# A fused AdaLN attention and mixture-of-experts kernel: one VectorE addition moved ahead of a multiplication, and GpSimd's splits in 256-column pieces

**Profiler page.** One profiled execution on the slowest core, in us unless ns is written; L12 is line 12 of the kernel. 1 busy time (PEld: TensorE's weight loads), 2 busy tenths in 40 slices (PEclk: granted clock), 3 DMA queues, 4 the chain that ended last, 5 costly groups with the idle time before them and its releaser, 6 DMA issues.

```text
span 901.2 us, 18091 instructions
## 1 busy us (share of the span) xinstructions
PE 879.4 (98%) x6022; PEld 808.6 (90%) x6022; DVE 623.0 (69%) x1453; ACT 506.3 (56%) x1475; POOL 370.4 (41%) x358
## 2 busy tenths in 40 slices
PE   7999999999999999999999999999998999999997
PEld 6899999999999999999988878888888899999886
DVE  5757676666667566656566656985778877777788
ACT  3645464645555454646454546665565767677722
POOL 3159991606007025031070044477756444444400
PEclk9999999999999999999999999999999999999999
DMA  6999999201010010012000120053937344447392
GB/s 198 348 311 295 309 297 300 77 2 54 1 54 1 2 54 1 1 54 94 1 24 25 63 94 24 22 176 129 350 123 267 101 132 126 126 125 249 122 289 94
DMA packets 81289, 115.26 MB, mean 128 GB/s; under 512 B 6953, under 2 KB 69806, under 8 KB 80944
## 3 DMA queue, kind: packets, MB, share of 16 engines
q1 hardware_dynamic: 38144, 55.80, 19.3%
q10 hardware_dynamic: 36192, 41.12, 16.3%
q0 software_dynamic: 6864, 17.19, 5.3%
HBM read 54.35 MB, written 59.60 MB: 126 GB/s over the span
## 4 chain that ended last, share of the span: by engine, by line
PE 77%; DVE 10%; ACT 4%; issue 4%; POOL 3%; DMA 1%; SPq 1%; DVEq 0%; ACTq 0%; POOLq 0%
PE bank L1689 32%; PE bank L1773 12%; PE bank L2166 7%; PE bank L1848 6%; PE bank L1827 5%; PE bank L2182 3%; PE bank L1836 3%; POOL hs L731 3%; PE bank L2186 2%; PE bank L2147 2%; PE bank L2122 1%; DVE hid_area L1114 1%; PE bank L2173 1%; PE bank L2174 1%; DVE work L1175 1%
## 5 line engine op out<-in xcount | busy, mean ns | idle before, releaser
L1114 DVE TENSOR_TENSOR hid_area<-bank,hid_area 112x128 fp32r<-112x128 f32 (+3 forms) x321 | 136.2, 425 | 79.5 <-ACT hid_area L833 31.1
L813 ACT ACTIVATE work<-bank,bqk_sb 128x256 f32<-128x256 f32 x192 | 78.3, 485 | 83.0 <-PE bank L1773 81.1
L746 POOL DMA_INDIRECT ys<-y_ring,dest x79 | 80.2, 1015 | 87.0 <-ACT y_ring L1021 81.5
L458 POOL TENSOR_TENSOR arena_a<-raw,fixed 128x512 fp32r<-128x512 f32 x21 | 23.6, 1126 | 208.5 <-DMA bv_sb<-in_bv 208.5
L1689 PE MATMUL bank<-arena_a,tok_area 128*128 128x256 f32 x768 | 107.4, 289 | 0.0
L2166 PE MATMUL bank<-wE,hid_area 128*128 x474 | 96.5, 339 | 4.1 <-DVE hid_area L1114 4.0
L1689 PE MATMUL bank<-hid_area,x_area 128*128 128x512 f32 x384 | 100.4, 400 | 0.0
L1689 PEld LDWEIGHTS bank<-arena_a,tok_area 128*128 128x128 f32 x768 | 95.8, 190 | 0.0
L2166 PEld LDWEIGHTS bank<-wE,hid_area 128*128 128x128 f32 x474 | 75.2, 190 | 6.8 <-issue 6.4
L1689 PEld LDWEIGHTS bank<-hid_area,x_area 128*128 128x128 f32 x384 | 68.2, 189 | 12.5 <-DVE hid_area L1114 0.5
L1206 DVE TENSOR_TENSOR work<-bank,bv_sb 128x512 f32<-128x512 f32 x64 | 44.2, 691 | 48.1 <-PE bank L1689 44.9
(11 more groups left out here) (218 smaller groups left out, 2042.9 us busy)
## 6 DMA issues: line engine op xcount, KB each, us to landing
hs<-h_even ACTq DMA_DIRECT2D x1, 36448.0 KB, 145.2
work<-hs SPq DMA_DIRECT2D x79, 134.0 KB, 2.2
we_raw<-in_we SPq DMA_DIRECT2D x16, 608.0 KB, 8.1
y_all<-ys SPq DMA_DIRECT2D x8, 1024.0 KB, 10.9
raw<-in_wqkv SPq DMA_DIRECT2D x8, 768.0 KB, 5.2
work<-in_x SPq DMA_DIRECT2D x4, 512.0 KB, 5.4
acc<-h_even SPq DMA_DIRECT2D x1, 2048.0 KB, 18.7
raw<-in_w SPq DMA_DIRECT2D x2, 1024.0 KB, 5.8
```

Source lines behind the costliest of these rows:

```text
L746: pool.indirect_dma_start(out=ys, out_offset=bass.IndirectOffsetOnAxis(ap=dest[:, i:i + 1], axis=0), in_=y_blk[i % Y_RING], in_offset=None ...
L813: last = nc.scalar.activation(qk_parts[:, j % 2, h, half, x], both_of(of)[:, x], ACT.Identity, bias=bqk_sb[:, r, HG * x + h:HG * x + h + 1])
L1114: return nc.vector.tensor_tensor(target, whole, high.bitcast(f32), ALU.subtract)
```

**Timings so far.**

- median of 3 runs: 902.01 us (900.31 to 902.41)
- profiled execution: 902.97 us, span 901.2 us, granted TensorE clock 0.998
- busy: TensorE, VectorE, ScalarE, GpSimd: 879.4, 623.0, 506.3, 370.4 us
- chain that ended last: TensorE 77%, VectorE 10%, ScalarE 4%, GpSimd 3%
- one unit with seven products: about 15.1 us
- VectorE's multiplication with the inverse sums, 64 times: shortest 691, median 693, longest 1786 ns
- GpSimd's high half, most of 512 columns, then of 768: 1.04, 1.47 us
- GpSimd's low half, most of 512 columns, then of 768: 1.29, 1.84 us

**Computes.**

```python
x1 = _ln(x) * (1.0 + scale1) + shift1
qkv = (x1 @ qkv_w + qkv_b).reshape(Bc, Tc, 3, H, DH)
q, k, v = (qkv[:, :, 0], qkv[:, :, 1], qkv[:, :, 2])
attn = jnp.einsum('bthd,bshd->bhts', q, k) * DH ** (-0.5)
attn = jax.nn.softmax(attn, axis=-1)
attn_out = jnp.einsum('bhts,bshd->bthd', attn, v).reshape(Bc, Tc, INNER)
attn_out = attn_out @ out_w + out_b
...
```

**Modification.** In `tail`, VectorE's addition of product 5 goes ahead of the second multiplication with the inverse sums (`normal(it, j, base, 1)`); the addition of product 6 stays behind it. Apart from that, GpSimd makes its halves (of weights, of sums of weights and of token differences) in pieces of 256 columns, where they had 512; the counts of its own semaphore follow. The additions and subtractions in `combined`, ahead of the splits, are not changed, and neither are the splits of the shared expert and the experts.

```diff
-        PIECE = 512
+        PIECE = 256
...
             def split_blocks(halves, whole, done, own):
 
                 hi, lo = halves
                 for k in range(KD):
-                    pool.tensor_tensor(hi[:, k], whole[:, k], ones[:, 0:1].to_broadcast([P, N]), ALU.mult)\
-                        .then_inc(s_pool_step, 1)
-                    pool.wait_ge(s_pool_step, own + k + 1)
-                    last = pool.tensor_tensor(lo[:, k], whole[:, k], hi[:, k].bitcast(f32), ALU.subtract)
+                    for first in range(0, N, PIECE):
+                        part = slice(first, first + PIECE)
+                        own += 1
+                        pool.tensor_tensor(hi[:, k, part], whole[:, k, part], ones[:, 0:1].to_broadcast([P, PIECE]), ALU.mult)\
+                            .then_inc(s_pool_step, 1)
+                        pool.wait_ge(s_pool_step, own)
+                        last = pool.tensor_tensor(lo[:, k, part], whole[:, k, part], hi[:, k, part].bitcast(f32), ALU.subtract)
                 last.then_inc(done, 1)
-                return own + KD
+                return own
...
             def tail(it, j, base, more):
+                if more and seven(it, j + 1):
+                    add_part(it, j + 1, 5, SUMS_OF, 3, 1, 1)
                 normal(it, j, base, 1)
                 if more and seven(it, j + 1):
-                    add_part(it, j + 1, 5, SUMS_OF, 3, 1, 1)
                     add_part(it, j + 1, 6, PLAIN_OF, 2, 0, 1)
```

More of the change, by code:

```diff
@@ L647, in _ @@
                     split(pool, wo_hl[:, 0], raw_o[0], s_wo_split, own + 1)
-                    own += 1
+                    own += 2
             def split_blocks(halves, whole, done, own):
@@ L697, in _ @@
                 split(pool, wqkv_hl[:, r], raw_qkv[r], s_wqkv_split, own + 1)
-                own += 3
+                own += 6
                 if hp < NHG - 1:
@@ L714, in _ @@
             pool.wait_ge(s_w2_loaded, 16)
-            split(pool, w2_hl, raw_w2, s_w12_split, own + 5)
-            own += 8
+            split(pool, w2_hl, raw_w2, s_w12_split, own + 9)
+            own += 16
             def split_shared(first, last, own):
```

**After the run.** Change in run time: -0.55%.

The changed kernel took 898.26 us (median of 20 runs, 895.57 to 901.48), the kernel before 902.88 us in 20 runs (899.54 to 907.19). The ratio is 0.9945, 95% interval 0.9933 to 0.9957: about 5.0 us or 0.55% faster. The profiled execution took 899.09 us, its span is 897.2 us.

A forecast was written before the change was run, and what follows sets the result against it. TensorE was taken to bound the attention; 902.0 - 1.9 (waits) + 0.3 (GpSimd's additional instructions) = about 900.5, set at 900.9 us since part of the waits may move to the turning; range 898.7 to 903.2 us.

The forecast's parts named there:

- an undisturbed unit gains nothing: Attention units without waits: a unit of about 15.1 us keeps its length, and TensorE gains nothing there.
- The sum: Ordinary unit: first addition about 426.73 to 427.37, multiplication through near 428.25 before the turning at 428.75, second addition near 428.9.
- where the gain would be: Units where GpSimd stretches the multiplication to 1.0 to 1.8 us from 0.69: seventh product stops waiting, shorter instructions reduce stretching.
- the size of that gain: Attention waits on VectorE: about half of 3.8 us comes off, entered as 1.9 us.
- that price of the waits: TensorE's waits for VectorE: 2.0 us in three places for additions, 1.8 us in two for multiplied exponentials.
- the half behind it: Of TensorE's 3.8 us of waits for VectorE, about half was taken off.
- the price: GpSimd before the first token difference: seven pairs grow about 0.4 us each, difference near 84.0, used at 84.19; 0.3 us allowed.
- The rival on the slow side: 256-column halves cost 762 ns, pairs grow 0.8 us, differences over 2 us late; about 905 us; slower by over 0.3%: 0.13.
- the feared lateness of the turning: Contended units, in the slow-side case: the multiplication now comes late for its turning; time about 905 us with late differences.

**Why the prediction was right about the place and wrong about the size.**

A unit here is one of the 32 steps of the attention loop, counted from 0. In units 3 to 26 TensorE makes the seven products for the next unit, and such a unit takes 15.11 us where nothing holds it up. The turning is TensorE's transposing of the multiplied exponentials.

**The cause of the 5 us.** VectorE's multiplication with the inverse sums has both its inputs in SBUF, the on-chip memory that GpSimd works on, and none in PSUM, the banks of TensorE's results. When it starts while GpSimd is in an instruction, it is held until that one is over: all 23 multiplications of the kernel before that took over 0.85 us in the attention end 0.546 to 0.551 us after the GpSimd instruction under way at their start, and all 25 of the kernel after 0.545 to 0.550 us. VectorE's additions and subtractions of the same size with an input in PSUM were never held (0.674 to 0.693 us in the kernel before, with GpSimd at work or not). In eight of the units with seven products this hold, in units 6 and 8 also that of the small negation ahead of the exponentials, ran over the slack, 5.91 us together; the change left about 0.8 us of it. In unit 16 the two multiplications went from 1.78 and 1.71 us to 0.96 and 0.93 us, the addition of product 5 no longer stood behind the second, and the unit went from 16.30 to 15.11 us. With GpSimd's splits and sums of the weights left out from the fourth pair of heads on, and the loads of the weights still running, units 8 to 26, which had held 4.89 us of it, all took 15.11 us: nothing but GpSimd's instructions makes the excess there. The Trainium skill, SBUF — State Buffer, section "SBUF: two separate sides", states that a VectorE instruction with two SBUF inputs and a GpSimd instruction that reads SBUF exclude each other, the first to start keeping the shared ports for its whole length. The trace agrees: a held multiplication, 0.69 us alone, ends 0.55 us past the end of GpSimd's instruction.

**Right: an undisturbed unit gains nothing.** The sum said that the addition, the multiplication and the second addition would still each be in time in their new order. They are (multiplication through at 424.63, needed at 425.16), and such a unit takes 15.11 us in both kernels.

**Right: where the gain would be,** in the units in which GpSimd stretches the multiplication, by the seventh product no longer waiting and by shorter holds.

**Wrong: the size of that gain.** The prediction took all that TensorE waits for VectorE as 2.0 us for the additions of products and 1.8 us for the multiplied exponentials, 3.8 us, and half of it, 1.9 us, as gain, less 0.3 us for GpSimd's additional work; about 5.0 us came. The step that failed is that price of the waits, and the half behind it. The 3.8 us were waits of the matmul rows alone, and a matmul shows only what is left of a wait after its weight load: the 0.83 us that the seventh product's load waited in unit 16 appear as 0.65 us at the matmul, the 0.48 us of the turning as 0.06 us. The 2.0 us lie in units 12, 16 and 20, but the 1.8 us lie in the first and the last unit (1.1 and 0.7 us), in none of those that make seven products; the last one's 0.7 us is there after the change too. The weight loads of the seven-product units waited 3.35 us for the addition of product 5, 2.03 us for the first multiplied half and 0.85 us for ScalarE's copies, 6.2 us, which agrees with the 5.91 us by which the units were too long. And not half but 5.1 of 5.9 us came back. From the 902.9 us of the kernel before that gives 897.8 us, close to the measured 898.3; the predicted 900.9 us and the low end of 898.7 were both too high.

**Nearly right: the price.** The prediction had each of seven pairs of halves ahead of the first token difference grow by 0.4 us, the difference come just in time, and 0.3 us go for it. A pair of halves of 512 columns did become 0.4 us longer (0.61 us for a high half of 256 columns, 0.74 us for an undisturbed low one), GpSimd took 2.9 us more up to there, and TensorE's load came 0.42 us late, once. With the short pieces alone it did not come late, so what of this TensorE sees varies with when GpSimd begins. The rival on the slow side, halves of 762 ns each (0.7 us more a pair by that figure, where the prediction says 0.8) and token differences over 2 us late, didn't come. Neither did the feared lateness of the turning: between 150 and 440 us the weight loads of the changed kernel have no wait.

**Which half did it.** Either is enough for most of it. With the addition moved alone the kernel took 899.2 us (ratio 0.9949, 0.9930 to 0.9968) and the units had 3.5 us less: the held second multiplication no longer stands ahead of the seventh product, and it starts later, when GpSimd's subtraction is nearly over; the first multiplication stays held (1.78 us). With the short pieces alone it took 898.3 us (0.9943, 0.9921 to 0.9966) and 4.4 us less: both multiplications are held for less. With both, 5.1 us less. The times of the three are not told apart by their intervals, and two profiles of the unedited kernel differ by 0.6 us over these units, so the step from 4.4 to 5.1 us is not shown either.

**What counts is which GpSimd instruction is met, and how much of it is left.** In units 12, 16 and 20 before, both multiplications began 0.06 to 0.12 us into a subtraction of 1.29 us, nearly the worst case, and a second profile of the same kernel gave the same 16.3 us. With long pieces and GpSimd merely given one unneeded 0.73 us addition ahead of each split of weights from the fourth pair of heads on, these units fell to 15.35 us and the kernel to 900.9 us (0.9974, 0.9961 to 0.9987). The multiplications then met a high half of 1.04 us and the added 0.73 us instruction, both about 0.2 us after their start; in units 15 and 19 one began in the last 0.05 us of a high half and was not held (0.69 us). So a shift can gain without shorter pieces. Whether shorter pieces, too, gain in part by moving GpSimd against VectorE wasn't separated from their length. Why the same instructions meet each time is likely the order of the work: GpSimd's split of the output weights waits for TensorE's products of the heads before (0.62 us, until 286.86, in unit 16). That is read from the program and the trace, holds for the second multiplication alone, and wasn't tested. It stays open as well why the shifted kernel's time fell by 2.3 us in the median where its profiled execution, the fastest of twelve, had 4.1 us less over its units.

**What to carry to other kernels.**

Price the waits of a repeated step by its length: take the start of the same instruction in each repetition, and the longer ones give the time that can come back; rows of waits at the matmul leave out what its weight load absorbs, and a total over the whole span can lie in stretches that the change doesn't touch. Where an instruction of VectorE that reads only SBUF has a longest time far above its shortest, look for the GpSimd instruction that was under way; in these traces the hold lasted for the rest of that one, so shorter GpSimd instructions, another order on VectorE or a shift of either can each take it off the path, and here the gains of the first two did not add up.

**What the runs showed of the hardware beyond that.**

The hold doesn't depend on the size of the VectorE instruction: the negation of four columns, 0.17 us alone, took up to 1.28 us in the kernel before, and all 16 that took over 0.2 us ended 0.026 to 0.033 us after the GpSimd instruction under way at their start. It goes both ways: a subtraction of 256 columns on GpSimd that started during a multiplication took 1.07 us in place of 0.74 (at 283.81 us in the kernel after) and ended 0.60 us after the multiplication.

TensorE's granted clock fell to its lower level (1.2 of 2.4 GHz) for a few microseconds between 20 and 34 us in five of the seven profiled executions, among them that of the changed kernel and the second one of the kernel before, but not the first. Stretch 28 to 31 us, first after, then before (busy time of each engine, granted clock, share and rate of DMA):

```profile
28.00:31.00 3.00, 3.00 (x15) 3.00 (x15) 1.85 (x6) 0.00 (x0) 1.26 (x2) 0.50 1.12 303
```

```profile
28.00:31.00 3.00, 3.00 (x27) 3.00 (x27) 1.67 (x10) 0.27 (x1) 1.30 (x2) 1.00 1.12 305
```

At half the clock 15 matmuls passed where 27 did, and the first unit's maximum started at 36.76 us in place of 35.26. This later start, less about 0.4 us by which the part behind the loop was shorter, is why the two profiled spans differ by 4.0 us only, though the units give 5.1; how much of the start is the clock's alone wasn't separated. What made the clock fall stays open. How busy TensorE was between 13 and 17 us doesn't tell the two cases apart: it kept its clock after 2.17 us of 4.00 (the kernel before) and 2.90 us (the addition moved alone), and lost it after 2.16 us (GpSimd's splits left out from the fourth pair of heads on) and 3.11 us (the kernel after).
